# x2 transposed by the tensor engine in every block, instead of by 32x32 transposes and row-block moves

## The chip, the cores and the metric

One core of a Trainium2 chip runs the kernel. The metric is the device time of one execution in microseconds (us), lower is better. The engines are named as the profile names them: PE is TensorE (PEld its weight loads), DVE is VectorE, ACT is ScalarE, POOL is GpSimd, SP is the engine that issues the DMAs.

## The reference

Two sequences of 2048 tokens with 512 features each go through two residual stages, all in float32.

```python
x = x + attn(layernorm(x))        # layernorm: (x - mean) / sqrt(var + eps), no scale
x = x + ffn(layernorm(x))
def attn(x):                      # Wi, Wf, Wg, Wo: 512 x 512
    i = silu(x @ Wi) * sigmoid(-(x @ Wf));  a = sigmoid(x @ Wf)
    o = scan over time of h = a * h + i
    rms = o * rsqrt(mean(o * o) + eps)
    return (rms * g_norm_weight * silu(x @ Wg)) @ Wo
def ffn(x):                       # 8 experts of rank 16, the 2 with the highest logits count
    out = x @ W.T;  logits = x @ gate_w.T
    wmat = softmax weights of the top 2, normalised, times 16, zero elsewhere
    h = x @ A[e].T for every expert e
    return out + (h * wmat) @ B
```

The input of the second stage, the layernorm of the first stage's result, is called x2 here. Its products with W, A and gate_w need the features on the partitions, but it is made with the tokens on the partitions: x2 has to be transposed. That transpose is what is changed.

## The kernel before

**Tiling.** The 4096 tokens are cut into 8 blocks of 512 tokens; odd and even blocks are the two sequences. A block has 4 tiles of 128 tokens and 4 chunks of 128 features. Every product is made in three fp32r matmuls (high by high, low by high, high by low part, L839 to L841), so each operand has a high part, a rounded copy made on ACT (`x2T_h`), and a low part, the rest, made on DVE (`x2T_l`).

**Steps.** `flow` runs 8 program steps with (prev, now, nxt). "Step j" below is the step in which block j is `now`. In it PE makes block j's projections (chunk 0 to 3, each with f, i and g into `psum_f`, `psum_i`, `psum_g`, 12 matmuls each) and its attention output (`psum_m`, `wo`), and in between the second stage of the block before, `prev`: `expert_first` (logits, the low ranks and half of W) behind chunk 2, then, behind chunk 3, four small transposes of `hw` (L899) and `expert_second`. Steps 2 to 5 run in a hardware loop, the others are written out. Each engine has its own instruction stream, in the order of the code; semaphores do the rest, and an engine waits at its next instruction.

**What paces the projections.** A bank of a projection is used again by the next chunk: `psum_i` is free when DVE has multiplied it with its sigmoid (`silu_i`, L600), which waits for the sigmoid made on ACT (`put`, L446). So PE's f, i, g of chunk c + 1 wait for ACT and DVE at chunk c. The scan (L610) follows on DVE.

**x2 before the change.** At the end of step j DVE normalises block j's four tiles (`norm2_apply`, L729). In blocks 0 and 7 it writes them to `xn` as they are, and PE transposes each tile in four matmuls with the identity (`norm2_transposes`, L850) into a bank of PSUM; ACT copies the bank to `x2T_h` (`t2_hi`, L431) and DVE makes `x2T_l` (`t2_lo`, L595). For block 0 this lies in step 1, tiles 0 and 1 behind chunk 1's f and tiles 2 and 3 behind chunk 1's g. In blocks 1 to 6 DVE writes a normalised tile to `o` and transposes it in squares of 32 x 32 (L733); in the next step ACT moves the row blocks to their partitions (`x2_moves`, L423, 32 moves of 32 x 256 for a block, half of them around chunk 0's sigmoids and half around chunk 1's) into `stats_bc` and `outb`, used here as scratch (`moved`), and ACT and DVE make `x2T_h` and `x2T_l` from there in halves (`x2_hi` L427, `x2_lo` L590). `expert_first` waits for `x2T_l`.

**The first stage's norm.** The statistics of the next block's layernorm are made on DVE behind chunk 1 (`norm1_stats`, L554 on), sent through DRAM, and subtracted by POOL (`centre`, L351).

The functions that the change touches, and what calls them:

Of the kernel before, what the change touches and what calls it, by code (L numbers as in the profile page):

```python
# [33 lines left out]
def hgrn_lora_moe(nc, x_in, xT_in, gn_in, wproj_in, wo_in, wffn_in, wb_in, out):  # L34
# [5 lines left out]
    NT = 4  # L40
    TOK = NT * P
    NBLK = NSEQ * SEQ // TOK
    NK = D // P
# [8 lines left out]
    QF, QI, QG = range(3)  # L52
    SQ = 32
    NSQ = P // SQ
    MOVES = 2 * NSQ * NSQ

    x_v = x_in.rearrange("b (t n p) d -> b t p n d", n=NT, p=P)
    xT_v = xT_in.rearrange("b (k p) (t m) -> b t p k m", p=P, m=TOK)
# [4 lines left out]
    with ctx:  # L63
# [6 lines left out]
        def sem(name):  # L70
            return ctx.enter_context(nc.semaphore(name))
# [71 lines left out]
        def is_block(b, j):  # L143

            return b is not None and isinstance(b.j, int) and b.j == j

        def transposed_by_pe(b):


            return is_block(b, 0) or is_block(b, NBLK - 1)  # L150

        def bank_t2(b, n):

            return tp[1] if n % 2 else tp[0] if is_block(b, 0) else bank[QG]


        T1_FIRST = [tp[1], tp[0], main[0], main[1]]
# [1 line left out]
        def tile_of(featT, n):  # L159

            return featT[:, :, n * P:(n + 1) * P]

        def half_of(featT, i):

            return featT[:, :, i * TOK // 2:(i + 1) * TOK // 2]

        def by_chunk(psum):

# [31 lines left out]
        s_bn1, s_mv1, s_ve1, s_xn1 = sem("bn1_done"), sem("mv1_done"), sem("ve1_ready"), sem("xn1_ready")  # L200
        s_st0, s_stT = sem("stats1_zeroed"), sem("stats_transposed")
        s_cen, s_xnT = sem("xT_centred"), sem("xnT_ready")
        s_x2sq, s_x2mv = sem("x2_squares_transposed"), sem("x2_squares_moved")
        s_bn2, s_mv2, s_ve2, s_xn2 = sem("bn2_done"), sem("mv2_done"), sem("ve2_ready"), sem("xn2_ready")


# [5 lines left out]
        def flow(eng, step):  # L212
# [10 lines left out]

        LAST = Block(NBLK - 1, 1, NBLK // 2 - 1)


        moved = [ap.rearrange("p (k t) -> p k t", k=NK) for ap in (
            stats_bc[:, :, :, :].rearrange("p n s t -> p (n s t)"), outb[:, :, :].rearrange("p n d -> p (n d)"))]

        def out_tile(b, n):  # L230

# [162 lines left out]
        def _(act):  # L394
# [15 lines left out]
                act.wait_ge(s_xnT, NK * (b.j - 1) + k + 1)  # L410
                nc.scalar.activation(xnT_h[:, k, :], xT[:, k, :], ACT.Copy).then_inc(s_t1hi, 1)

            def x2_moves(b, i, groups):


                act.wait_ge(s_x2sq, NT * (b.j - 1) + (i + 1) * NT // 2)
                for q in groups:
                    for r in range(NSQ):
                        src = xn[q * SQ:(q + 1) * SQ, i * NT // 2:(i + 1) * NT // 2, :].rearrange(
                            "p n (k r t) -> p k r n t", r=NSQ, t=SQ)[:, :, r]  # L420
                        dst = moved[i][r * SQ:(r + 1) * SQ].rearrange(
                            "p k (n q t) -> p k n q t", q=NSQ, t=SQ)[:, :, :, q]
                        nc.scalar.activation(dst, src, ACT.Copy).then_inc(s_x2mv, 1)  # L423

            def x2_hi(b, i):
                act.wait_ge(s_x2mv, MOVES * (b.j - 1) + (i + 1) * MOVES // 2)
                nc.scalar.activation(half_of(x2T_h, i), moved[i], ACT.Copy).then_inc(s_t2hi, NT // 2)  # L427

            def t2_hi(b, n):
                act.wait_ge(s_t2, n + 1 + (0 if is_block(b, 0) else NT))  # L430
                nc.scalar.activation(tile_of(x2T_h, n), by_chunk(bank_t2(b, n)), ACT.Copy).then_inc(s_t2hi, 1)  # L431

            def forget(b, c):
# [61 lines left out]
            def step(prev, now, nxt):  # L495
                if prev is None:
                    split_weights(G1)
                    split_weights(G2)
                moves = prev is not None and not transposed_by_pe(prev)
                for c in range(NK):  # L500
                    forget(now, c)
                    if prev is None and c > 0:
                        split_weights((G_FFN0, G_WO, G_FFN1)[c - 1])
                    if moves and c < 2:
                        x2_moves(prev, c, (0, 1))
                    put(now, c)
                    if moves and c == 0:
                        x2_moves(prev, c, (2, 3))
                    if prev is None and c == 0:
                        split_weights(G3)  # L510
                    if prev is None and c == 3:
                        split_weights(G_B)
                    output_gate(now, c)
                    if prev is not None and c == 3:
                        hw_hi(prev)
                    if moves and c == 1:
                        x2_moves(prev, c, (2, 3))
                    if is_block(prev, 0) and c == 1:
                        t2_hi(prev, 2)
                        t2_hi(prev, 3)  # L520
                    square(now, c)
                    if is_block(prev, 0) and c == 0:
                        t2_hi(prev, 0)
                        t2_hi(prev, 1)
                    og_hi(now, c)
                    if moves and c < 2:
                        x2_hi(prev, c)
                    if prev is not None and c == 2:
                        expert_inputs(prev)
                if nxt is not None:  # L530
                    for k in range(NK):
                        t1_hi(now, nxt, k)
                if prev is not None:
                    act.wait_ge(s_hw, prev.j + 1)
# [6 lines left out]
        def _(dve):  # L541
# [40 lines left out]
            def t1_lo(b, k):  # L582
                dve.wait_ge(s_t1hi, NK * b.j + k + 1)
                nc.vector.tensor_tensor(xnT_l[:, k, :], xT[:, k, :], xnT_h[:, k, :].bitcast(F32),
                                        ALU.subtract).then_inc(s_t1lo, 1)

            def x2_lo(b, i):

                dve.wait_ge(s_t2hi, NT * b.j + (i + 1) * NT // 2)
                nc.vector.tensor_tensor(half_of(x2T_l, i), moved[i], half_of(x2T_h, i).bitcast(F32),  # L590
                                        ALU.subtract).then_inc(s_t2lo, NT // 2)

            def t2_lo(b, n):
                dve.wait_ge(s_t2hi, NT * b.j + n + 1)
# [117 lines left out]

            def norm2_apply(b, n):

                by_pe = transposed_by_pe(b)
                if n == 0:
                    if is_block(b, 0):
                        dve.wait_ge(s_wlo_pool, len(BY_POOL))
                    elif is_block(b, 1):
                        dve.wait_ge(s_t2, NT)  # L720
                    else:
                        dve.wait_ge(s_x2mv, MOVES * (b.j - 1))
                    if not by_pe:
                        dve.wait_ge(s_sq, NK * b.j + NK)
                elif not by_pe:
                    dve.wait_ge(s_x2sq, NT * (b.j - 1) + n)
                dve.wait_ge(s_rstd2, NT * b.j + n + 1)
                dst = xn[:, n, :] if by_pe else o[:, :]
                nc.vector.tensor_scalar(dst, x1[:, n, :], mv2[:, n, 0:1], rstd2[:, n:n + 1],  # L729
                                        ALU.subtract, ALU.mult).then_inc(s_xn2, 1)  # L730
                if not by_pe:
                    dve.wait_ge(s_xn2, NT * b.j + n + 1)
                    nc.vector.transpose(xn[:, n, :], o[:, :]).then_inc(s_x2sq, 1)  # L733

            nc.vector.memset(stats1[:, :], 0.0).then_inc(s_st0, 1)
            nc.vector.memset(carry[:, :, :], 0.0).then_inc(s_zero, 1)
# [33 lines left out]
            def step(prev, now, nxt):  # L770
# [3 lines left out]
                for c in range(NK):  # L774
                    silu_i(now, c)
                    if c == 2 and prev is not None and nxt is not None:
                        norm1_send(nxt)
                    scan(now, c)
                    if prev is not None and c == 3:
                        hw_lo(prev)  # L780
                    if is_block(prev, 0) and c == 1:
                        t2_lo(prev, 2)
                        t2_lo(prev, 3)
                    if prev is None and c == 0:
                        split_weights(G3)
                    gated(now, c)
                    if is_block(prev, 0) and c == 0:
                        t2_lo(prev, 0)
                        t2_lo(prev, 1)
                    og_lo(now, c)  # L790
                    if prev is not None and not transposed_by_pe(prev) and c < 2:
                        x2_lo(prev, c)
                    if c == 1 and nxt is not None:
                        norm1_stats(nxt)
                    if c == 2 and prev is not None:
                        expert_inputs(prev)
                    if c == 2 and prev is None:
                        norm1_send(nxt)
# [36 lines left out]
        def _(pe):  # L835
# [16 lines left out]

            def norm2_transposes(b, n):

                if n == 0 and is_block(b, 0):
                    pe.wait_ge(s_x1, NT)
                elif n == 1:
                    pe.wait_ge(s_ms, NSQ * (b.j + 1))
                elif n > 1:
                    pe.wait_ge(s_t2lo, NT * b.j + n - 1)  # L860
                transposes(b, n, bank_t2(b, n), s_xn2, s_t2)
# [109 lines left out]
            def step(prev, now, nxt):  # L971
# [1 line left out]
                projection(now, 0, QI)  # L973
                projection(now, 0, QG)
                projection(now, 1, QF)
                if is_block(prev, 0):
                    norm2_transposes(prev, 0)
                    norm2_transposes(prev, 1)
                projection(now, 1, QI)
                projection(now, 1, QG)  # L980
                if is_block(prev, 0):
                    norm2_transposes(prev, 2)
                    norm2_transposes(prev, 3)
                for q in range(3):
# [67 lines left out]
```

## Time and profile before

| | |
|---|---|
| runs of before, median of 3 | 559.64 us (558.13 to 560.25) |
| span of the profiled execution, first to last instruction | 554.3 us |
| PE busy in it | 523.1 us, 94% |
| DVE busy | 444.6 us, 80% |
| ACT busy | 245.7 us, 44% |
| POOL busy | 102.5 us, 18% |
| DMA | 61 GB/s over the span |

The time of the profiled execution itself was not taken apart from its span; against the median, 559.64 - 554.3 = 5.4 us lie outside the span. PE's matmuls are pipelined and their records overlap (a record of a 512-column matmul is about 0.40 us long, and the next starts 0.233 us after it), so PE's pace is read from starts, not from busy time. A share of busy time is a mean over the whole span; where PE waits is read from single steps.

### The profile page before, as it was taken

How to read it: one execution, taken by the hardware profiler on the slowest of the kernel's cores; microseconds unless marked ns; L12 is line 12 of the kernel's file. 1: busy time of each engine (PE TensorE's matmuls, PEld its weight loads, DVE VectorE, ACT ScalarE, POOL GpSimd, SP SyncE). 2: the span in 40 equal slices, each digit the busy share in tenths (PEclk: the TensorE clock that was granted, in tenths of full speed). 3: DMA queues.
4: the chain of work that ended last, by engine and by line, in shares of the span. 5: the costliest groups of instructions: out<-in, count | busy, mean ns of one | idle time of the engine just before them, and what ended most of it. 6: DMA issues, size and time to landing. Idle time of an engine off the chain costs nothing.

```text
span 554.3 us, 7449 instructions
## 1 busy us (share of the span) xinstructions
PE 523.1 (94%) x2598; PEld 444.0 (80%) x2598; DVE 444.6 (80%) x872; ACT 245.7 (44%) x504; POOL 102.5 (18%) x103
## 2 busy tenths in 40 slices
PE   8988799999997999989999899998999999999997
PEld 7867588898786987878879788788887888878887
DVE  7798999897489975899758997689866898577573
ACT  5643234322953239532594317923079321973020
POOL 3085520312003120031100321031200402000110
PEclk9998899999998999999999999998999999999999
DMA  7911040122101231012401024010140110000202
GB/s 265 330 51 39 0 152 2 40 76 91 61 3 38 77 111 42 1 39 76 151 0 38 0 76 151 0 38 27 50 153 0 39 45 32 2 0 2 76 2 76
DMA packets 15644, 33.96 MB, mean 61 GB/s; under 512 B 1664, under 2 KB 1664, under 8 KB 15488
## 3 DMA queue, kind: packets, MB, share of 16 engines
q1 hardware_dynamic: 15616, 33.61, 17.0%
q8 instruction: 15, 0.25, 0.2%
q14 instruction: 13, 0.11, 0.1%
HBM read 25.18 MB, written 8.42 MB: 61 GB/s over the span
## 4 chain that ended last, share of the span: by engine, by line
issue 48%; PE 29%; DVE 10%; POOL 7%; ACT 4%; DMA 1%; SPq 0%; POOLq 0%; DVEq 0%; ACTq 0%
PE psum_m L839 4%; PE psum_m L840 4%; PE psum_m L841 4%; POOL xT L351 4%; POOL rstd L388 2%; PE psum_f L839 1%; DVE o L610 1%; PE psum_i L839 1%; PE psum_i L841 1%; PE psum_f L841 1%; PE psum_i L840 1%; PE psum_f L840 1%; DVE value L605 1%; PE psum_t L839 1%; PE psum_t L840 1%
## 5 line engine op out<-in xcount | busy, mean ns | idle before, releaser
L839 PE MATMUL psum_i<-xnT_h,wproj_h 128*128 128x512 f32 x128 | 51.9, 405 | 10.9 <-DVE value L600 10.9
L839 PE MATMUL psum_m<-wffn_h,x2T_h 128*128 128x324 f32 x188 | 60.2, 320 | 0.0
L840 PE MATMUL psum_m<-wffn_l,x2T_h 128*128 128x324 f32 x188 | 59.4, 316 | 0.0
L841 PE MATMUL psum_m<-wffn_h,x2T_l 128*128 128x324 f32 x188 | 59.3, 315 | 0.0
L600 DVE TENSOR_TENSOR value<-psum_i,value 128x512 f32<-128x512 f32 x32 | 22.0, 688 | 43.3 <-ACT value L446 43.3
L839 PE MATMUL psum_f<-xnT_h,wproj_h 128*128 128x512 f32 (+1 forms) x132 | 51.5, 390 | 0.0
L840 PE MATMUL psum_i<-xnT_l,wproj_h 128*128 128x512 f32 x128 | 51.2, 400 | 0.0
L841 PE MATMUL psum_i<-xnT_h,wproj_l 128*128 128x512 f32 x128 | 51.2, 400 | 0.0
L841 PE MATMUL psum_f<-xnT_h,wproj_l 128*128 128x512 f32 (+1 forms) x132 | 51.2, 388 | 0.0
L840 PE MATMUL psum_f<-xnT_l,wproj_h 128*128 128x512 f32 (+1 forms) x132 | 51.1, 387 | 0.0
L839 PE MATMUL psum_g<-xnT_h,wproj_h 128*128 128x512 f32 x128 | 50.9, 397 | 0.0
L441 ACT ACTIVATE decay<-psum_f 128x512 f32<-128x512 f32 x32 | 18.8, 589 | 71.8 <-PE psum_f L841 71.6
L840 PE MATMUL psum_g<-xnT_l,wproj_h 128*128 128x512 f32 x128 | 50.6, 395 | 0.0
L841 PE MATMUL psum_g<-xnT_h,wproj_l 128*128 128x512 f32 x128 | 50.5, 394 | 0.0
L351 POOL TENSOR_TENSOR xT<-xT,stats_bc 128x512 f32<-128x512 f32 x28 | 37.8, 1380 | 37.6 <-DMA stats_bc<-stats_row 37.6
L610 DVE TENSOR_TENSOR_SCAN o<-decay,carry,value 128x512 f32<-128x512 f32 x32 | 42.3, 1322 | 1.1
L423 ACT ACTIVATE stats_bc<-xn 32x256 f32<-32x256 f32 x96 | 39.8, 414 | 2.2
L423 ACT ACTIVATE outb<-xn 32x256 f32<-32x256 f32 x96 | 39.8, 414 | 2.2
L839 PEld LDWEIGHTS psum_i<-xnT_h,wproj_h 128*128 128x128 f32 x128 | 24.4, 191 | 19.5 <-DVE value L600 13.9
L462 ACT ACTIVATE inject<-o 128x512 f32<-128x512 f32 x24 | 15.2, 633 | 55.3 <-DVE o L610 55.2
L839 PE MATMUL psum_m<-wo_h,ogT_h 128*128 128x512 f32 x96 | 39.0, 406 | 0.0
L840 PE MATMUL psum_m<-wo_l,ogT_h 128*128 128x512 f32 x96 | 38.4, 400 | 0.0
(174 smaller groups left out, 1294.1 us busy)
## 6 DMA issues: line engine op xcount, KB each, us to landing
x_seq<-in_x SPq DMA_DIRECT2D x7, 1024.0 KB, 5.3
xT<-in_xT SPq DMA_DIRECT2D x7, 1024.0 KB, 7.6
out<-outb SPq DMA_DIRECT2D x28, 256.0 KB, 2.0
stats_bc<-stats_row SPq DMA_DIRECT2D x7, 512.0 KB, 3.6
xn<-in_wffn SPq DMA_DIRECT2D x2, 648.0 KB, 5.0
x_seq<-in_x SPq DMA_DIRECT2D x4, 256.0 KB, 3.8
x<-in_wo SPq DMA_DIRECT2D x1, 1024.0 KB, 6.1
out<-x SPq DMA_DIRECT2D x4, 256.0 KB, 2.0
```

The costliest lines, as they stand in the source:

```text
L351: nc.gpsimd.tensor_tensor(part, part, stats_bc[:, :, 0, :], ALU.subtract).then_inc(s_cen, 1)
L388: nc.gpsimd.tensor_tensor(rstd2[:, n:n + 1], ve2[:, n:n + 1], minus_half[:, 0:1], ALU.pow).then_inc(s_rstd2, 1)
L423: nc.scalar.activation(dst, src, ACT.Copy).then_inc(s_x2mv, 1)
L441: nc.scalar.activation(decay[:, :], bank[QF][:, :], ACT.Sigmoid).then_inc(s_decay, 1)
L462: nc.scalar.activation(dst[:, :], o[:, :], ACT.Square).then_inc(s_sq, 1)
L600: nc.vector.tensor_tensor(value[:, :], bank[QI][:, :], value[:, :], ALU.mult).then_inc(s_u, 1)
L605: nc.vector.tensor_tensor(value[:, :], value[:, :], inject[:, :], ALU.mult).then_inc(s_v, 1)
L610: nc.vector.tensor_tensor_scan(o[:, :], decay[:, :], value[:, :], state, ALU.mult, ALU.add).then_inc(s_scan, 1)
L839: nc.tensor.matmul(dst, lh, rh, start=start and t == 0, stop=False)
L840: nc.tensor.matmul(dst, lh, rl, start=False, stop=False)
L841: last = nc.tensor.matmul(dst, ll, rh, start=False, stop=stop and t == len(terms) - 1)
```

## The change

Blocks 1 to 6 are treated as block 0 is: DVE writes the normalised tiles to `xn`, PE transposes them in the next step behind chunk 1's f and g, and `t2_hi` and `t2_lo` read the bank. The 32 x 32 transposes, the 32 moves, `x2_hi` and `x2_lo` go. Banks: `psum_t0` for even and `psum_t1` for odd tiles. Block 7, which has no next step, is as before. The core of the diff:

```diff
         def bank_t2(b, n):
-            return tp[1] if n % 2 else tp[0] if is_block(b, 0) else bank[QG]
+            return tp[1] if n % 2 else bank[QG] if is_block(b, NBLK - 1) else tp[0]
...
# ACT
             def t2_hi(b, n):
-                act.wait_ge(s_t2, n + 1 + (0 if is_block(b, 0) else NT))
+                act.wait_ge(s_t2, NT * b.j + n + 1)
...
                     forget(now, c)
-                    if moves and c < 2:
-                        x2_moves(prev, c, (0, 1))
                     put(now, c)
-                    if moves and c == 0:
-                        x2_moves(prev, c, (2, 3))
...
                     output_gate(now, c)
-                    if moves and c == 1:
-                        x2_moves(prev, c, (2, 3))
-                    if is_block(prev, 0) and c == 1:
+                    if prev is not None and c == 1:
                         t2_hi(prev, 2)
                         t2_hi(prev, 3)
                     square(now, c)
-                    if is_block(prev, 0) and c == 0:
+                    if prev is not None and c == 0:
                         t2_hi(prev, 0)
                         t2_hi(prev, 1)
                     og_hi(now, c)
-                    if moves and c < 2:
-                        x2_hi(prev, c)
...
# DVE
             def norm2_apply(b, n):
-                by_pe = transposed_by_pe(b)
                 if n == 0:
                     if is_block(b, 0):
                         dve.wait_ge(s_wlo_pool, len(BY_POOL))
-                    elif is_block(b, 1):
-                        dve.wait_ge(s_t2, NT)
                     else:
-                        dve.wait_ge(s_x2mv, MOVES * (b.j - 1))
-                    if not by_pe:
-                        dve.wait_ge(s_sq, NK * b.j + NK)
-                elif not by_pe:
-                    dve.wait_ge(s_x2sq, NT * (b.j - 1) + n)
+                        dve.wait_ge(s_t2, NT * b.j)
                 dve.wait_ge(s_rstd2, NT * b.j + n + 1)
-                dst = xn[:, n, :] if by_pe else o[:, :]
-                nc.vector.tensor_scalar(dst, x1[:, n, :], mv2[:, n, 0:1], rstd2[:, n:n + 1],
+                nc.vector.tensor_scalar(xn[:, n, :], x1[:, n, :], mv2[:, n, 0:1], rstd2[:, n:n + 1],
                                         ALU.subtract, ALU.mult).then_inc(s_xn2, 1)
-                if not by_pe:
-                    dve.wait_ge(s_xn2, NT * b.j + n + 1)
-                    nc.vector.transpose(xn[:, n, :], o[:, :]).then_inc(s_x2sq, 1)
...
                     scan(now, c)
-                    if is_block(prev, 0) and c == 1:
+                    if prev is not None and c == 1:
                         t2_lo(prev, 2)
                         t2_lo(prev, 3)
...
                     gated(now, c)
-                    if is_block(prev, 0) and c == 0:
+                    if prev is not None and c == 0:
                         t2_lo(prev, 0)
                         t2_lo(prev, 1)
                     og_lo(now, c)
-                    if prev is not None and not transposed_by_pe(prev) and c < 2:
-                        x2_lo(prev, c)
...
# PE
             def norm2_transposes(b, n):
-                if n == 0 and is_block(b, 0):
-                    pe.wait_ge(s_x1, NT)
+                if n == 0 and not is_block(b, NBLK - 1):
+                    pe.wait_ge(s_x1, NT * b.j + NT)
...
                 projection(now, 1, QF)
-                if is_block(prev, 0):
+                if prev is not None:
                     norm2_transposes(prev, 0)
                     norm2_transposes(prev, 1)
                 projection(now, 1, QI)
                 projection(now, 1, QG)
-                if is_block(prev, 0):
+                if prev is not None:
                     norm2_transposes(prev, 2)
                     norm2_transposes(prev, 3)
```

How the streams change is seen at two places. The first is PE's stream in the loop (steps 2 to 5), where chunk 1's f ends and chunk 1's i begins. Before:

```order
L841 MATMUL psum_f<-xnT_h,wproj_l 128x512
L839 MATMUL psum_i<-xnT_h,wproj_h 128x512
L840 MATMUL psum_i<-xnT_l,wproj_h 128x512
L841 MATMUL psum_i<-xnT_h,wproj_l 128x512
L839 MATMUL psum_i<-xnT_h,wproj_h 128x512
```

And the same place with the change (L781 to L783 are the three products there, L792 the transposes):

```order
L783 MATMUL psum_f<-xnT_h,wproj_l 128x512
L798 ISA
L790 REGISTER_ALU
L792 MATMUL psum_t0<-ident,xn 128x128 x4
L790 REGISTER_ALU
L792 MATMUL psum_t1<-ident,xn 128x128 x4
L781 MATMUL psum_i<-xnT_h,wproj_h 128x512
L782 MATMUL psum_i<-xnT_l,wproj_h 128x512
```

Eight transposes now stand between the two groups; eight more stand in the same way between chunk 1's g and chunk 2's f. The second place is ACT's stream in the loop, chunk 0 of a step: the sigmoids of f (decay, inject), of i (value) and of g (gate), the square and the copy of the gated output. Before:

```order
L441 ACTIVATE decay<-psum_f 128x512
L442 ACTIVATE inject<-psum_f 128x512
L416 ISA
L423 ACTIVATE stats_bc<-xn 32x8x32 x8
L446 ACTIVATE value<-psum_i 128x512
L423 ACTIVATE stats_bc<-xn 32x8x32 x8
L452 ACTIVATE gate<-psum_g 128x512
L462 ACTIVATE osum<-o 128x512
L468 ACTIVATE ogT_h<-gate 128x512
L426 ISA
L427 ACTIVATE x2T_h<-stats_bc 128x4x256
```

With the change:

```order
L411 ACTIVATE decay<-psum_f 128x512
L412 ACTIVATE inject<-psum_f 128x512
L416 ACTIVATE value<-psum_i 128x512
L422 ACTIVATE gate<-psum_g 128x512
L432 ACTIVATE osum<-o 128x512
L400 ISA
L401 ACTIVATE x2T_h<-psum_t0 128x4x128
L400 REGISTER_ALU
L401 ACTIVATE x2T_h<-psum_t1 128x4x128
L438 ACTIVATE ogT_h<-gate 128x512
```

The sixteen moves ahead of and behind the sigmoid of i are gone, and the two copies of the transposed tiles stand ahead of the copy of the gated output.

## Rows read from the trace of the kernel before

**Rows 1.** The page: busy us, share of the span, instructions.

```profile
PE 523.1 (94%) x2598; PEld 444.0 (80%) x2598; DVE 444.6 (80%) x872; ACT 245.7 (44%) x504; POOL 102.5 (18%) x103
```

**Rows 2.** Who waited for whom: us in total, times, longest us.

```profile
DVE value L600 <- ACT value L446: 43.3, 19, 3.7
PE psum_i L839 <- DVE value L600: 10.9, 7, 3.2
PE psum_t L899 <- DVE hw L661: 10.0, 5, 2.9
```

**Rows 3.** ACT in step 2, chunk 1, in time: start us, us, instruction.

```profile
147.98 3.48 ACT L423 ACTIVATE outb<-xn 32x256 f32<-32x256 f32 x8
151.48 0.60 ACT L446 ACTIVATE value<-psum_i 128x512 f32<-128x512 f32 x1
```

**Rows 4.** PE in step 2: first matmul of chunk 2's f, i and g.

```profile
148.65 0.39 PE L839 MATMUL psum_f<-xnT_h,wproj_h 128*128 128x512 f32 x1
...
152.86 0.50 PE L839 MATMUL psum_i<-xnT_h,wproj_h 128*128 128x512 f32 x1 [1.26 <-DVE value L600]
...
155.75 0.43 PE L839 MATMUL psum_g<-xnT_h,wproj_h 128*128 128x512 f32 x1
```

**Rows 5.** Stretches: steps 1, 2, 3, 2 to 6, 7 (from PE's first matmuls).

```profile
core 0: us, PE busy (x) PEld busy (x) DVE busy (x) ACT busy (x) POOL busy (x), PEclk, DMA share, GB/s
67.54:131.85 64.31, 64.31 (x329) 55.14 (x328) 58.21 (x122) 19.82 (x39) 12.19 (x13) 1.00 0.17 58
131.85:200.41 68.56, 64.44 (x314) 54.63 (x313) 55.51 (x109) 32.25 (x69) 10.56 (x11) 0.98 0.16 54
200.41:266.49 66.08, 63.10 (x314) 53.26 (x313) 53.51 (x107) 32.28 (x69) 10.32 (x10) 1.00 0.15 56
131.85:466.47 334.62, 318.31 (x1561) 269.19 (x1560) 271.25 (x537) 161.31 (x345) 52.66 (x50) 0.99 0.16 55
466.47:527.87 61.40, 60.08 (x301) 50.99 (x300) 42.80 (x88) 29.95 (x65) 3.70 (x5) 1.00 0.05 18
```

**Rows 6.** Stretches after two waits, and step 1's transposes; columns as above.

```profile
176.65:180.00 3.35, 2.96 (x12) 2.96 (x13) 3.25 (x6) 0.93 (x2) 0.00 (x0) 0.50 0.00 0
378.05:381.40 3.35, 3.35 (x15) 3.35 (x14) 3.25 (x6) 0.71 (x2) 0.00 (x0) 0.50 0.00 0
77.00:89.00 12.00, 12.00 (x62) 9.90 (x61) 10.98 (x18) 5.82 (x11) 0.34 (x1) 1.00 0.47 171
```

**Rows 7.** PE in step 1: transposes and first matmuls of i, g.

```profile
78.74 1.04 PE L850 MATMUL psum_t<-ident,xn 128*128 128x128 f32 x8
79.53 0.48 PE L839 MATMUL psum_i<-xnT_h,wproj_h 128*128 128x512 f32 x1
...
82.41 0.40 PE L839 MATMUL psum_g<-xnT_h,wproj_h 128*128 128x512 f32 x1
...
85.21 1.04 PE L850 MATMUL psum_t<-ident,xn 128*128 128x128 f32 x8
```

**Rows 8.** DVE and PE in step 1, and DVE in step 2 (last row).

```profile
82.00 1.28 DVE L595 TENSOR_TENSOR x2T_l<-psum_t,x2T_h 128x512 fp32r<-128x512 f32 x2
...
106.84 0.69 DVE L661 TENSOR_TENSOR hw<-h,wmat 128x512 f32<-128x512 f32 x1
...
109.93 0.60 PE L899 MATMUL psum_t<-ident,hw 128*128 128x128 f32 x4
...
175.30 1.69 DVE L661 TENSOR_TENSOR hw<-h,wmat 128x512 f32<-128x512 f32 x1
```

**Rows 9.** Groups by line: busy us, mean ns, idle ahead of it.

```profile
L733 DVE STREAM_TRANSPOSE xn<-o 128x512 f32<-128x512 f32 x24 | 17.1, 712 | 0.8
L423 ACT ACTIVATE outb<-xn 32x256 f32<-32x256 f32 x96 | 39.8, 414 | 2.2
...
L431 ACT ACTIVATE x2T_h<-psum_t 128x512 fp32r<-128x512 f32 x6 | 3.3, 594 | 4.1 <-PE psum_t L850 4.1
```

**Rows 10.** The transposes' records: ns min/median/max.

```profile
L850 PE MATMUL psum_t<-ident,xn x32: 270/272/329, 6.2 to 536.6; 128*128 128x128 f32 x32
```

More of the change, by code:

```diff
@@ L54, in hgrn_lora_moe @@
     NSQ = P // SQ
-    MOVES = 2 * NSQ * NSQ
     x_v = x_in.rearrange("b (t n p) d -> b t p n d", n=NT, p=P)
@@ L145, in is_block @@
             return b is not None and isinstance(b.j, int) and b.j == j
-        def transposed_by_pe(b):
-            return is_block(b, 0) or is_block(b, NBLK - 1)
         def bank_t2(b, n):
-            return tp[1] if n % 2 else tp[0] if is_block(b, 0) else bank[QG]
+            return tp[1] if n % 2 else bank[QG] if is_block(b, NBLK - 1) else tp[0]
         T1_FIRST = [tp[1], tp[0], main[0], main[1]]
@@ L161, in tile_of @@
             return featT[:, :, n * P:(n + 1) * P]
-        def half_of(featT, i):
-            return featT[:, :, i * TOK // 2:(i + 1) * TOK // 2]
         def by_chunk(psum):
@@ L202, in hgrn_lora_moe @@
         s_cen, s_xnT = sem("xT_centred"), sem("xnT_ready")
-        s_x2sq, s_x2mv = sem("x2_squares_transposed"), sem("x2_squares_moved")
         s_bn2, s_mv2, s_ve2, s_xn2 = sem("bn2_done"), sem("mv2_done"), sem("ve2_ready"), sem("xn2_ready")
@@ L224, in hgrn_lora_moe @@
         LAST = Block(NBLK - 1, 1, NBLK // 2 - 1)
-        moved = [ap.rearrange("p (k t) -> p k t", k=NK) for ap in (
-            stats_bc[:, :, :, :].rearrange("p n s t -> p (n s t)"), outb[:, :, :].rearrange("p n d -> p (n d)"))]
         def out_tile(b, n):
@@ L411, in t1_hi @@
                 nc.scalar.activation(xnT_h[:, k, :], xT[:, k, :], ACT.Copy).then_inc(s_t1hi, 1)
[L413 to L427, printed above, removed]
             def t2_hi(b, n):
-                act.wait_ge(s_t2, n + 1 + (0 if is_block(b, 0) else NT))
+                act.wait_ge(s_t2, NT * b.j + n + 1)
                 nc.scalar.activation(tile_of(x2T_h, n), by_chunk(bank_t2(b, n)), ACT.Copy).then_inc(s_t2hi, 1)
@@ L498, in step @@
                     split_weights(G2)
-                moves = prev is not None and not transposed_by_pe(prev)
                 for c in range(NK):
@@ L585, in t1_lo @@
                                         ALU.subtract).then_inc(s_t1lo, 1)
[L587 to L591, printed above, removed]
             def t2_lo(b, n):
```

## Prediction

> **What bounds the kernel now.** I read the page first, for the busiest engine: PE, 94% of the span, with DVE at 80% and ACT at 44% [rows 1]. Then the view of waits, for what PE waits for: 10.9 us at `psum_i` for DVE's product with the sigmoid (L600), and 10.0 us at the transposes of `hw` (L899) for DVE's L661 [rows 2]. The longest of the seven waits at `psum_i`, 3.2 us, lies in step 0, which the change doesn't touch; the other six, 7.7 us together, are one in each of steps 2 to 7, at chunk 2's i. DVE itself is not short of time there: the same view has it waiting 43.3 us for ACT's sigmoid of i. ACT's timeline in step 2 says why: the sigmoid of chunk 1's i (L446) starts at 151.48, when eight moves of 3.48 us together end [rows 3]; PE's group for chunk 2's i then starts at 152.86, after 1.26 us of idle time [rows 4]. So the moves, on an engine that is busy less than half of the time, hold PE through ACT's order.
>
> The third view is the table by step. Step 1 already transposes block 0's x2 on PE, at the places in the stream where the change puts it for the other blocks, and it makes the same projections, expert products and attention output as steps 2 to 6. It took 64.31 us, and PE was busy in all of it; step 2 took 68.56, step 3 66.08, steps 2 to 6 together 334.62 (66.92 each), step 7, which has no next block and ends where its own extra transposes begin, 61.40 [rows 5]. Step 1 is the measurement from which I argue: same work, PE transposes in, waits out.
>
> **The change part by part.**
>
> *Added on PE:* 16 transposes a block for six blocks. In step 1 eight of them start at 78.74 and the next matmul at 79.53: 0.79 us. The group behind them takes 2.88 (79.53 to 82.41) where an undisturbed one takes 2.80 (82.41 to 85.21), so eight cost 0.88, a block 1.76, six blocks 10.6 us, all of it on the path, since PE is what paces the step [rows 7]. The other bound is their recorded duration, 272 ns [rows 10]: if they ran one behind the other, 4.35 a block. I take the starts, which are the same instructions at the same place; the records overlap.
>
> The Trainium skill ("TensorE: Matmul & The Clock Gate", Part 4: PE-mode transpose) gives about 275 ns for a 128 x 128 transpose within a kernel. By it, as an estimate, six blocks would cost 16 x 6 x 0.275 = 26 us and the change would lose. The trace has that figure as the record's length (272 ns) but 98 ns from start to start.
>
> *Removed on ACT:* 32 moves of 414 ns a block [rows 9], 13.2 us, and the two copies of halves; added are four copies of 594 ns, 2.4 us. The windows agree: ACT is busy 32.25 us in step 2, 19.82 in step 1 [rows 5]. By itself worth nothing, ACT is not the bound; its worth is the wait at chunk 2's i. Step 2's f group lasts from 148.65 to 152.86, 4.21 instead of 2.80, and the i group behind it 2.89 (to 155.75) [rows 4]: 1.41 + 0.09 = 1.5 us a step, in steps 2 to 7.
>
> *Removed on DVE:* four 32 x 32 transposes a block of 712 ns [rows 9] at the end of a step, and the halves' low parts; added four low parts, two in 1.28 us [rows 8]. In step 1 DVE, busy 58.21 us of 64.31, still never held PE.
>
> *The wait for hw.* In steps 2 to 6 DVE's second half of the step (statistics, `expert_inputs`, hw) starts late because chunk 1's sigmoid and x2's low part were late. In step 1 hw starts at 106.84 and takes 0.69, and PE reaches L899 at 109.93: 2.4 us to spare [rows 8]. I take this wait as gone: 10.0 us of idle time. The bound on the other side is all of it kept.
>
> *The clock.* Behind two of the waits for hw, in steps 2 and 5, the granted clock was 0.50 for 3.35 us, that is 1.2 instead of 2.4 GHz, 1.7 us lost each time; through step 1's transposes it was 1.00 [rows 6]. PE ran without a pause there. With the waits gone I expect both falls to go.
>
> *New waits.* PE's first transposes wait for block j's x1 and xn, made by DVE before PE is far into the step; queued behind is chunk 1's i. The third tile's wait for the first tile's low part: in step 1 that is done at about 82.7 (half of the 1.28 us from 82.00), PE comes there at 85.21 [rows 7, 8], 2.5 us to spare. From step 2 on DVE comes to its first product of a step earlier than in step 1, which follows the long start with the weights, so the slack should not be smaller. On ACT the two copies stand ahead of `ogT_h` and the next f sigmoid, again as in step 1. The norm's wait for the earlier block's transposes is met half a step before. SP and POOL keep their order.
>
> **The sum.** Steps 2 to 6: 5 x 64.31 = 321.55 instead of 334.62, -13.1. Step 7 had the wait at chunk 2's i but none at L899: -1.5 + 1.76 = +0.3. Together -12.8, span 554.3 to 541.5. From the other side: idle time 7.7 + 10.0, some 0.25 us of slow start behind each of the eleven waits (from rows 4: 0.15 in the f group beyond the idle time, 0.09 in the next), 2.8, and two falls of the clock, 3.4, make 23.9 removed against 10.6 added: -13.3. I take -12.8. What lies around the span, 5.4 us if the profiled execution was like the median, stays: 559.64 - 12.8 = 546.8.
>
> **The rivals.** (a) *The wait for hw stays in part.* POOL's centring of the next block runs at that time, and DVE's hw took 1.69 us in step 2 against 0.69 in step 1 [rows 8]; the operations move relative to each other, and half of the 10.0 us could stay, with a fall of the clock: 553. Against it, step 1's 2.4 us of slack. Wholly kept, with both falls: 546.8 + 10.0 + 1.2 of slow starts + 3.4 = 561, slightly slower or no change. (b) *The transposes cost their records.* 4.35 a block instead of 1.76 adds 6 x 2.59 = 15.5: 562, slower; it decides from 3.9 us a block. Step 1's starts speak against it. (c) *The transposes pull the clock down.* Each pair of tiles on PE would be followed by a fall of 1.7 us as seen behind the waits: twelve of them, 20 us, 567, slower; the point is 7.5 falls. Step 1's two groups passed at 1.00 [rows 6].
>
> The same page of the Trainium skill says that the full clock doesn't engage for transposes. By that rule (c) would happen; step 1's granted clock doesn't bear it out.
>
> (d) *The moves did not hold PE* and only another wait takes over: then the transposes' 10.6 come on top of unchanged waits, 570. Step 1 speaks against it, as it has neither.
>
> **How the numbers follow.** The forecast, 546.8, has a chance of 0.88; its own range is 544.5 to 549.0: the runs of before lie 0.3% apart, and one fall of the clock more or less is 1.7. (a) in part has 0.06, (a) wholly 0.02, (b) 0.01, (c) 0.02, (d) 0.01. The range 544.5 to 550.5 takes in a little of (a). 0.5% is 2.8 us, about what a measurement of this kernel can tell from no change: faster than 556.8 are the forecast and (a) in part, 0.94; (a) wholly is split between same and slower: 0.02 and 0.04.
>
> **What would show it.** Right: steps 2 to 6 of about 64.3 us each with ACT busy some 20; no idle time of PE at chunk 2's i and none at L899; eight transposes every 0.8 us; a granted clock of 1.00 from step 1 on. Wrong: PE idle ahead of the transposes for xn or a low part, L899 still waiting for hw, a clock of 0.50 behind a group of transposes, or steps 2 to 6 unlike step 1, the one step on which nearly all of the sum rests.

## The result, and the profile after

| | before | changed |
|---|---|---|
| median | 559.54 us (558.13 to 560.25, 4 runs) | 543.76 us (542.91 to 544.85, 4 runs) |
| profiled execution: span | 554.3 us | 541.8 us |
| profiled execution: its own time | not recorded with the result; a copy with a span of 554.5 took 556.27 | 543.62 us |

The ratio is 0.9728, 95% interval 0.9698 to 0.9758. The forecast was 546.8 with a range of 544.5 to 550.5: the sign was right, the gain was 15.8 us where 12.8 were forecast, and the time lies 0.7 us below the range. The span of the changed kernel, 541.8, is within 0.3 of the 541.5 that the sum gave. So the sum held inside the span and the error lies in the step from the span to the time.

The page of the changed kernel, to be held against [rows 1] (engine, busy us, share of the span, instructions):

```profile
PE 527.7 (97%) x2694; PEld 452.5 (84%) x2694; DVE 429.7 (79%) x860; ACT 172.0 (32%) x324; POOL 102.2 (19%) x103
```

ACT lost 74 us of work and 180 instructions, PE got 96 instructions and 4.6 us more busy time, in a span that is 12.5 us shorter.

The table by step of the changed kernel, with the columns of [rows 5], cut at PE's first matmuls of steps 1, 2 and 3, for steps 2 to 6 together, and for step 7:

```profile
67.48:131.81 64.33, 64.33 (x329) 55.17 (x328) 57.90 (x121) 19.73 (x39) 12.45 (x13) 1.00 0.16 58
131.81:196.13 64.32, 64.32 (x329) 55.15 (x328) 52.23 (x106) 20.00 (x39) 10.53 (x11) 1.00 0.17 58
131.81:453.39 321.58, 321.58 (x1642) 275.72 (x1640) 260.09 (x530) 100.05 (x195) 52.73 (x51) 1.00 0.16 58
453.39:514.91 61.52, 61.52 (x318) 52.83 (x317) 39.38 (x82) 17.61 (x35) 3.10 (x5) 1.00 0.05 18
```

Step 2 has become step 1: 64.32 us, PE busy in all of it, ACT busy 20 us instead of 32, the clock at 1.00. Steps 2 to 6 take 321.58 where 334.62 stood; the forecast was 321.55.

The view of waits, PE's rows alone (us in total, times, longest):

```profile
PE psum_t L881 <- DVE osq_part L643: 3.9, 1, 3.9
PE psum_i L781 <- DVE value L555: 3.2, 1, 3.2
PE psum_f L909 <- POOL expert_no L324: 1.5, 1, 1.5
PE psum_t L792 <- DVE xn L698: 1.3, 1, 1.3
PE psum_g L792 <- DVE xn L676: 0.4, 1, 0.4
```

All but the last are in step 0 or ahead of it, the last is in the tail. The six waits at chunk 2's i and the five at the transposes of `hw` in [rows 2] are gone. The transposes cost what they did in step 1: in step 2 of the changed kernel eight start at 143.01, the next group at 143.80 and the one behind it at 146.69, so 0.79 + 0.09 us; in [rows 7] it was 0.79 + 0.08.

```profile
143.01 1.04 PE L792 MATMUL psum_t<-ident,xn 128*128 128x128 f32 x8
143.80 0.48 PE L781 MATMUL psum_i<-xnT_h,wproj_h 128*128 128x512 f32 x1
...
146.69 0.40 PE L781 MATMUL psum_g<-xnT_h,wproj_h 128*128 128x512 f32 x1
```

DVE's hw is done early, in step 2 of the changed kernel (start us, us, instruction):

```profile
170.90 0.69 DVE L616 TENSOR_TENSOR hw<-h,wmat 128x512 f32<-128x512 f32 x1
```

PE comes to its transposes of hw at 174.21, 2.6 us after hw is done, against 2.4 in step 1 [rows 8], and without a wait:

```profile
174.21 0.60 PE L841 MATMUL psum_t<-ident,hw 128*128 128x128 f32 x4
```

### The profile page after: what moved, and what is told of

Its sections match the earlier page's. It is cut to its first block, busy times and chain, and to the rows that moved or that the text cites. A ratio compares the mean times of both kernels' runs of the same rounds, so it can differ in the third digit from the quotient of the medians.

```text
span 541.8 us, 7419 instructions
## 1 busy us (share of the span) xinstructions
PE 527.7 (97%) x2694; PEld 452.5 (84%) x2694; DVE 429.7 (79%) x860; ACT 172.0 (32%) x324; POOL 102.2 (19%) x103
## 4 chain that ended last, share of the span: by engine, by line
PE 89%; DVE 7%; ACT 1%; DMA 1%; issue 1%; SPq 0%; DVEq 0%; ACTq 0%
PE psum_m L781 10%; PE psum_m L782 10%; PE psum_m L783 10%; PE psum_f L781 5%; PE psum_i L782 5%; PE psum_i L781 5%; PE psum_i L783 5%; PE psum_f L783 5%; PE psum_f L782 5%; PE psum_g L781 5%; PE psum_g L782 5%; PE psum_g L783 5%; PE psum_t L781 3%; PE psum_t L782 3%; PE psum_t L783 3%; PE psum_t L792 2%
## 5 line engine op out<-in xcount | busy, mean ns | idle before, releaser
L781 PE MATMUL psum_m<-wffn_h,x2T_h 128*128 128x324 f32 x188 | 59.0, 314 | 0.0
L782 PE MATMUL psum_m<-wffn_l,x2T_h 128*128 128x324 f32 x188 | 58.3, 310 | 0.0
L783 PE MATMUL psum_m<-wffn_h,x2T_l 128*128 128x324 f32 x188 | 58.2, 310 | 0.0
L781 PE MATMUL psum_i<-xnT_h,wproj_h 128*128 128x512 f32 x128 | 51.9, 405 | 3.2 <-DVE value L555 3.2
L781 PE MATMUL psum_f<-xnT_h,wproj_h 128*128 128x512 f32 (+1 forms) x132 | 52.0, 394 | 0.0
L783 PE MATMUL psum_i<-xnT_h,wproj_l 128*128 128x512 f32 x128 | 51.2, 400 | 0.0
L783 PE MATMUL psum_f<-xnT_h,wproj_l 128*128 128x512 f32 (+1 forms) x132 | 51.2, 388 | 0.0
L781 PE MATMUL psum_g<-xnT_h,wproj_h 128*128 128x512 f32 x128 | 50.6, 395 | 0.0
L783 PE MATMUL psum_g<-xnT_h,wproj_l 128*128 128x512 f32 x128 | 50.5, 395 | 0.0
L371 POOL TENSOR_TENSOR rr<-ms,minus_half 128x4 f32<-128x4 f32 x8 | 11.6, 1453 | 146.0 <-DVE ms L652 146.0
L781 PE MATMUL psum_m<-wo_h,ogT_h 128*128 128x512 f32 x96 | 38.9, 405 | 0.0
L422 ACT ACTIVATE gate<-psum_g 128x512 f32<-128x512 f32 x32 | 19.2, 599 | 62.0 <-PE psum_g L783 62.0
L783 PE MATMUL psum_m<-wo_h,ogT_l 128*128 128x512 f32 x96 | 38.4, 400 | 0.0
L374 POOL TENSOR_TENSOR rstd<-ve,minus_half 128x1 f32<-128x1 f32 x32 | 23.2, 725 | 70.0 <-DVE ve L666 70.0
```

Of the source, the lines that this page charges most:

```text
L371: nc.gpsimd.tensor_tensor(rr[:, :], ms[:, :], minus_half[:, :], ALU.pow).then_inc(s_rr, 1)
L374: nc.gpsimd.tensor_tensor(rstd2[:, n:n + 1], ve2[:, n:n + 1], minus_half[:, 0:1], ALU.pow).then_inc(s_rstd2, 1)
L422: nc.scalar.activation(gate[:, :], bank[QG][:, :], ACT.Sigmoid).then_inc(s_gate, 1)
L781: nc.tensor.matmul(dst, lh, rh, start=start and t == 0, stop=False)
L782: nc.tensor.matmul(dst, lh, rl, start=False, stop=False)
L783: last = nc.tensor.matmul(dst, ll, rh, start=False, stop=stop and t == len(terms) - 1)
```

## The experiments

**The kernel before, again, with the clock of each run.** No edit. It asks where the 3 us come from that the span does not show.

> The kernel before, unchanged, for the span and the granted clock of each of its runs. With the change every run lay 1.8 us above its span; the prediction took 5.4 us from the one profiled execution of before. Theory: 1.8 us lie around the span here too, the median run has a span of about 557.7, and its mean granted clock is lower than the 0.988 of the profiled execution by about 0.003 for each further fall of the clock behind a wait of PE (1.7 us each): two more falls in a median run. Rival one: spans stay at 554.3 and 5.4 us lie around them. Rival two: spans are longer at the same clock of 0.988, so the waits themselves were longer in the timed runs.

Measured: 556.43 us median of 12 runs (552.74 to 560.47); the runs of before beside them on that chip have a median of 557.66 (554.23 to 561.65, 35 runs); ratio 0.9982 (0.9951 to 1.0013). Every one of these 47 runs lies 1.76 to 1.86 us above its own span. So 1.8 us lie around the span and not 5.4; with the change it is the same (1.80 to 1.85 in the four runs of the result). Rival one is out: the spans reach from 550.9 to 559.8. What goes with them is the mean granted clock. The 75 runs of before on three chips that this run and two later ones list, by clock:

```
clock   runs  median us
0.994     1    552.74
0.991     4    554.36
0.988    15    555.77
0.985    16    556.75
0.982    15    558.54
0.979     6    559.44
```

The other 18 lie in between or at 0.978 and below (560.1 to 561.7). A fall of the clock of 3.35 us at 0.50 takes 0.003 from the mean over this span; a step of 0.003 goes with 0.9 to 1.8 us here, 1.3 in the mean from 0.994 to 0.979. The profiled execution of before stood at 0.988, which is four falls: the two of [rows 6], and two in step 0 (0.50 from 43.5 to 46.9 us and from 64.0 to 67.4). The two of [rows 6] come with the two longest of the five waits for hw, 2.87 and 2.02 us; the other three, of 1.65 to 1.76, have none in this execution:

```profile
177.04 1.12 PE L899 MATMUL psum_t<-ident,hw 128*128 128x128 f32 x4 [2.87 <-DVE hw L661]
376.84 0.66 PE L899 MATMUL psum_t<-ident,hw 128*128 128x128 f32 x4 [2.02 <-DVE hw L661]
```

Most runs stand lower than 0.988. The forecast of two more falls in a median run holds for the first four runs only if their 559.5 is read off this table (0.979 to 0.982, two to three more), as their own clocks are not on record; on this chip it is one more, since its median is 2 us lower. Rival two is not out for a part of it: runs with the same clock still differ by 3 us (0.988: 554.2 to 557.7 on this chip). A straight line through the 75 clocks and times gives 1.3 us for each 0.003 as well, and leaves a standard deviation of 1.0 us out of 2.0.

**PE's wait filled, first try.** Fourteen products of the identity ahead of the `hw` transposes in steps 2 to 6 of before:

```diff
+                if b is not LAST and not is_block(b, 0) and not is_block(b, NBLK - 2):
+                    pe.wait_ge(s_x1w, NT * b.j + NT)
+                    for _ in range(14):
+                        nc.tensor.matmul(main[0][:, 0:P], ident[:, :], ident[:, :], start=True, stop=True)
                 pe.wait_ge(s_hw, b.j + 1)
```

> The kernel before, with 14 matmuls of the identity (result not used) ahead of the four hw transposes in steps 2 to 6, so that PE works through most of its wait for hw; the wait stays, its idle time shrinks by about 1.5 us. Theory (the timed runs of before have more falls of the clock behind those waits than the profiled execution had): no falls from step 1 on, clock 0.994 in all runs, span near 554.3 - 3.4 = 551, time near 553, closer together than before's runs. Rival (falls are not tied to these waits, or the waits are longer in the timed runs): the clock stays at 0.98 to 0.99 and the time at 558 to 560.

Measured: 557.92 us (557.24 to 559.05, 12 runs), ratio 1.0002 (0.9983 to 1.0021), clock 0.988 to 0.994. The time missed the 553, by a fault of the experiment: a float32 product went out as two instructions, and the fillers lasted 3.1 us, longer than the waits they were to fill (start us, us, instruction; step 2 of this kernel).

```profile
173.71 3.29 PE L900 MATMUL psum_m<-ident 128*128 128x128 f32 x28
```

The other half came out: the runs lie within 1.8 us of one another, where before's on the same chip spread over 7.4, and the profile shows no fall from step 1 on. It does not tell the sum of the falls.

**PE's wait filled, second try.** The same with 7.

```diff
-                    for _ in range(14):
+                    for _ in range(7):
```

> As the kernel with 14 filler matmuls, now with 7. The 14 took 223 ns each, 3.1 us, longer than the wait they were to fill, so each of steps 2 to 6 became 1.15 us longer than in before; 7 take 1.6 us and fit into the shortest wait. Theory (the further falls of the clock in before follow the waits for hw): no falls from step 1 on in most runs, clock 0.99 or above, 5.8 us less than with 14: 552 to 553, which is before less its falls (about 5 in a median run, 2 of them in step 0). Rival (falls come from elsewhere): the clock as in before, 0.98 to 0.988, and 555 to 558.

Measured: 554.06 us (552.68 to 555.54, 12 runs) against 557.83 for before on that chip (554.32 to 560.99, 17 runs); ratio 0.9937 (0.9914 to 0.9959). The clock is 0.988 in four runs, 0.991 in one and 0.994 in seven. The wait for hw is down to 2.8 us in all, none longer than 1.0, and steps 2 to 6 keep the clock (columns as in [rows 5]):

```profile
132.78:465.10 332.32, 323.20 (x1632) 274.85 (x1631) 272.50 (x539) 161.63 (x345) 52.63 (x50) 1.00 0.16 56
```

The work of PE that is of any use can start no earlier than in before, since it waits for the same hw; only the pause is filled, and the kernel gains 3.8 us at the median and more than half of its scatter. That points to a further cost of these waits, beyond the idle time: the falls behind them. Their mean clock is 0.0076 above before's on that chip, which at 1.3 us for each 0.003 makes 3.3 us, an estimate; slow starts behind the five waits, put at 0.25 us each in the prediction, could be in the rest and weren't measured apart. The 552 to 553 expected was missed by 1 us. Where the falls of the four runs at 0.988 lie was not profiled.

**The transposes twice.** In the changed kernel, each group of four for blocks 1 to 6 made twice into the same bank:

```diff
+                if not is_block(b, 0) and not is_block(b, NBLK - 1):
+                    pe.wait_ge(s_xn2, NT * b.j + n + 1)
+                    for k in range(NK):
+                        nc.tensor.transpose(bank_t2(b, n)[:, k * P:(k + 1) * P], xn[:, n, k * P:(k + 1) * P], ident[:, :])
                 transposes(b, n, bank_t2(b, n), s_xn2, s_t2)
```

> The changed kernel with each group of four transposes of blocks 1 to 6 made twice into the same bank; 96 more transposes. Theory (98 ns from start to start, all on the path): 6 x 16 x 0.098 = 9.5 us more, 553.3, and a clock of 1.00 through them. Rival one (they cost their record of 272 ns): 26 us more, 570. Rival two (PE has slack in these steps and hides them): 543.8. Rival three (more transposes pull the clock down): falls behind them, 1.7 us each.

Measured: 554.98 us (554.25 to 556.11, 10 runs), span 552.1, 10.3 more than the changed kernel's. Steps 2 to 6 of this kernel, columns as above:

```profile
131.68:461.98 330.30, 330.30 (x1722) 284.44 (x1721) 260.07 (x530) 101.78 (x195) 52.67 (x51) 1.00 0.15 56
```

(330.30 - 321.58) / 5 = 1.74 us for 16 more transposes: 109 ns each, all of it on the path, at a clock of 1.00. The four groups of four in step 2 start at 142.87, 143.30, 143.74 and 144.17, 0.43 to 0.44 us apart, which is 109 ns for each transpose; the 98 of the expectation is too low. The first two:

```profile
142.87 0.60 PE L806 MATMUL psum_t<-ident,xn 128*128 128x128 f32 x4
143.30 0.60 PE L792 MATMUL psum_t<-ident,xn 128*128 128x128 f32 x4
```

The theory holds in that they are priced by their starts and lie on the path; the record of 272 ns, no cost at all, and a fall of the clock are out. The time grew by more than the span, 11.2 us at the median: five of the ten runs lie 2.1 to 3.3 us above their span instead of 1.8, and why is open. By the Trainium skill ("TensorE: Matmul & The Clock Gate", Part 4: PE-mode transpose) a transpose took about 275 ns in one kernel, and the full clock does not engage for transposes. Here the record's length is close to that (272 ns) but is not the price, and eight or sixteen transposes between matmuls passed at the full clock; a longer run of transposes was not made.

**The moves back on ACT.** The changed kernel, with the 32 moves of a block at their old places in ACT's stream, to scratch that nothing reads. The 32 x 32 transposes on DVE stay out.

```diff
                     forget(now, c)
+                    if moves and c < 2:
+                        x2_moves(prev, c, (0, 1))
                     put(now, c)
+                    if moves and c == 0:
+                        x2_moves(prev, c, (2, 3))
...
                     output_gate(now, c)
+                    if moves and c == 1:
+                        x2_moves(prev, c, (2, 3))
                     if prev is not None and c == 1:
                         t2_hi(prev, 2)
```

> The changed kernel, with the 32 moves of each of blocks 1 to 6 put back on ACT at their old places, from xn to scratch that nothing reads; PE still transposes. Theory (ACT's order holds PE): PE waits again. Chunk 2's i is reached 1.8 us later than before because of the transposes, so that wait may be covered, but the copies of tiles 2 and 3 come behind sixteen moves at about 24 us into the step, so DVE's gate product of chunk 1 is late and PE waits at chunk 2's g, 1 to 2 us a step, and hw is late again by 1 to 3 us in steps 2 to 6: 553 to 566. Rival (the gain came from the 32 x 32 transposes taken off DVE, not from ACT): 543.8 to 546, no wait of PE.

Measured: 556.34 us (555.64 to 558.29, 10 runs), span 553.8. PE's only row of waits that the changed kernel has not, and ACT's stream in step 2 that leads to it:

```profile
PE psum_g L805 <- DVE gate L594: 9.5, 6, 1.6
```

```profile
151.91 3.48 ACT L412 ACTIVATE outb<-xn 32x256 f32<-32x256 f32 x8
155.42 1.08 ACT L416 ACTIVATE x2T_h<-psum_t 128x512 fp32r<-128x512 f32 x2
```

DVE's gate product, behind its two low parts, and PE:

```profile
157.25 0.68 DVE L594 TENSOR_TENSOR gate<-psum_g,gate 128x512 f32<-128x512 f32 x1
...
157.99 0.51 PE L805 MATMUL psum_g<-xnT_h,wproj_h 128*128 128x512 f32 x1 [1.56 <-DVE gate L594]
```

As expected, the wait moved from chunk 2's i to chunk 2's g, since the copies of tiles 2 and 3 stand behind the moves, DVE's low parts behind the copies, and its gate product (157.25) behind those. Steps 2 to 6 grew by (331.46 - 321.58) / 5 = 1.98 us each (132.12 to 463.58 of this trace). So the moves at these places hold PE without the 32 x 32 transposes; whether by their place or by their work, the next run asks. These six waits of up to 1.6 us did not pull the clock down as some of before's waits did: it is 1.00 over steps 2 to 6 of this trace, and the runs lie within 2.7 us of one another. The second half of the expectation failed: hw was not late, PE has no wait there.

**The moves spread.** The kernel before, with the same 32 moves a block, cut into pieces of one to seven and laid where ACT was idle, the last ones and the second `x2_hi` in chunk 2; the second `x2_lo` behind the scan of chunk 2. No transposes on PE in steps 2 to 7. On ACT (the second argument is the half, the third its moves, 0 to 15; AHEAD is half 0, 0 to 3, then half 0, 11 to 14, then half 1, 5 to 8):

```diff
                     forget(now, c)
-                    if moves and c < 2:
-                        x2_moves(prev, c, (0, 1))
+                    if moves and c < 3:
+                        x2_moves(prev, *AHEAD[c])
                     put(now, c)
-                    if moves and c == 0:
-                        x2_moves(prev, c, (2, 3))
+                    if moves and c == 0:
+                        x2_moves(prev, 0, range(4, 9))
+                    if moves and c == 1:
+                        x2_moves(prev, 0, range(15, 16))
+                        x2_hi(prev, 0)
+                        x2_moves(prev, 1, range(0, 2))
+                    if moves and c == 2:
+                        x2_moves(prev, 1, range(9, 16))
+                        x2_hi(prev, 1)
...
                     square(now, c)
+                    if moves and c == 0:
+                        x2_moves(prev, 0, range(9, 11))
+                    if moves and c == 1:
+                        x2_moves(prev, 1, range(2, 5))
```

> The kernel before, its 32 moves kept, but spread over the idle time of ACT in chunks 0 to 2, so that none stands for long ahead of a sigmoid that PE waits for; no transposes on PE in steps 2 to 7. Theory (ACT's order and not the moves themselves held PE): no wait at chunk 2's i, and none of the 10.6 us for PE's transposes. DVE's second low part comes behind the scan of chunk 2, so expert_first may wait for it and hw may still be late by 0 to 2.5 us in steps 2 to 6: 534 to 549. Rival (the moves cost PE whatever their order): 556 or more.

Measured: 542.52 us (541.28 to 543.05, 4 runs), ratio 0.9728 (0.9686 to 0.977): 2.2 us below the changed kernel on the same chip (544.73, the last run of this section), with the moves and the 32 x 32 transposes in place. The waits at chunk 2's i and for hw are gone; the one that takes their place is the one foreseen, `expert_first` for the second half of x2's low part:

```profile
PE psum_m L851 <- DVE x2T_l L599: 7.3, 6, 1.5
```

**The statistics earlier.** As the last, and `norm1_stats` of the next block behind chunk 0 instead of chunk 1 in steps 2 to 6:

```diff
-                    if c == 1 and nxt is not None:
+                    if c == (0 if moves else 1) and nxt is not None:
                         norm1_stats(nxt)
```

> As the kernel with the moves spread, and the statistics of the next block's first norm (3.3 us on DVE) made behind chunk 0 instead of chunk 1, so that DVE has x2's low part and hw done earlier. Theory: no wait of PE from step 1 on but for some tenths at expert_first; steps 2 to 6 of 62.6 us (64.3 less 1.76), span 541.8 - 10.6 = 531, time 533 to 536: faster than both kernels. Rival: DVE, held by the statistics ahead of chunk 1's product, makes chunk 2's i wait again: 540 or more.

Measured: 539.45 us (538.29 to 541.17, 5 runs), ratio 0.967 (0.9635 to 0.9705). Faster than both kernels, but 3.5 us short of the upper end of the theory: the wait for the low part fell from 7.3 to 4.4 us in all and did not go.

**High and low part tile by tile.** As the last, with `x2_hi` and `x2_lo` made for each tile (128 x 512) instead of each half (128 x 1024), so that `expert_first` can begin its third tile when that tile is ready.

```diff
-                nc.scalar.activation(half_of(x2T_h, i), moved[i], ACT.Copy).then_inc(s_t2hi, NT // 2)
+                for m in range(NT // 2):
+                    nc.scalar.activation(tile_of(x2T_h, i * NT // 2 + m), tile_of(moved[i], m), ACT.Copy).then_inc(s_t2hi, 1)
```

> As the kernel with the moves spread and the statistics made early, where expert_first's third tile waited 0.7 to 0.9 us in steps 2 to 6 and 0.26 in step 7 for the second half of x2's low part. Here the high and low parts are made tile by tile (128 x 512 each) instead of by halves, so the third tile's low part is ready about 1 us earlier. Theory: that wait goes, 4 to 5 us less, 535, PE without idle time from step 1 on. Rival: four operations instead of two add their fixed time on ACT and DVE and the wait stays: 539 or more.

Measured: 534.46 us (532.88 to 535.55, 6 runs), ratio 0.9597 (0.9559 to 0.9635). Steps 2 to 6 of this kernel, columns as above:

```profile
134.67:447.57 312.90, 312.90 (x1562) 267.40 (x1560) 269.38 (x551) 165.03 (x355) 55.45 (x51) 1.00 0.16 59
```

62.58 us a step, PE busy in all of it: the changed kernel's 64.32 less the 1.76 of the transposes is 62.56. ACT works 33 us a step here, as in before, and DVE does the 32 x 32 transposes, as in before.

**The changed kernel again.** No edit, on the chip of the spread kernels.

> The changed kernel, unchanged, on a chip with many runs beside it. Theory: PE has no wait from step 1 on, so no fall of the clock there; spans of 541 to 543, time 1.8 us above them, clock 0.993 or 0.994 in all runs, 543.8 with a scatter of 2 us, where before scatters by 8 us. Against before's median of this chip, 557 to 558, a ratio of 0.975. Rival: the clock also falls with the change in some runs, and the scatter is as wide as before's.

Measured: 544.73 us (543.29 to 545.81, 6 runs) against 557.83 (17 runs of before), ratio 0.9771 (0.9739 to 0.9804): a gain of 13.1 us here, not 15.8 (before is 1.7 us faster than next to the result, the changed kernel 1.0 us slower). The scatter is 2.5 us against 6.7. The clock was not 0.993 or more in all runs, as the theory had it: three runs stand at 0.987, with 544.69 to 545.81. Their falls weren't profiled, so it is open where they lie; the two profiled executions of the changed kernel (0.994 and 0.993) have theirs in step 0.

## Why the prediction was right in the span and wrong in the time

*Right: that step 1 stands for steps 2 to 6.* 64.32 us a step for the 64.31 used. The terms in it came out: the transposes at 0.88 for eight, no wait at chunk 2's i, none for hw, a clock of 1.00. Twice the transposes doubled their price, so it was on the path in full. One reading was off without touching the sum: the "98 ns from start to start" is 0.79 / 8, but the matmul behind the eighth transpose starts 0.03 us after it; the transposes start 109 ns apart, and 0.88 / 8 is 110.

*Right: that ACT's order was what held PE.* With the moves back at their places PE waited again, though at chunk 2's g, and though DVE's transposes stayed out; with the moves spread, PE's waits at chunk 2's i and for hw went, though DVE's transposes stayed in. None of the rivals (a) to (d) took place.

*Small: step 7 and the tail.* Step 7 took +0.12 us (61.40 to 61.52) instead of +0.3. What lies behind step 7 grew from 26.4 us (554.3 - 527.87) to 26.9 (541.8 - 514.91), which the sum had at nothing. The two partly cancel, so that the span came out within 0.3 us is in that part luck.

*Wrong: "What lies around the span, 5.4 us if the profiled execution was like the median, stays".* The condition was false. Around the span lie 1.8 us. The profiled execution of before must then have taken some 556.1, and it was 3.5 us faster than the median run. I put the whole of the distance between a profiled span and a median into a constant, and a constant cannot be gained. The runs of before differ in their span, and most of that goes with their granted clock: more falls than the two of [rows 6] behind PE's waits. In the four runs of the result the changed kernel stands at 0.993 or 0.994, so beyond about two falls none is left there; in three of the six later runs it stands at 0.987. So the step that failed is the 5.4 us held constant: 1.8 of it is, and the other some 3.5 us are time inside the spans of ordinary runs. The term of the clock, 3.4 us in the profiled execution, is the one that was most likely mis-sized, by up to 3.5 in a median run of the first four. With 1.8 around the span the sum would have given 541.5 + 1.8 = 543.3. That the waits for hw cause a good part of the falls is shown by the fillers, which took the mean clock from 0.984 to 0.992 and 3.8 us off the median by filling that pause alone; that all of the 3.5 is falls is not shown, as runs at one clock still differ by 3 us.

*Part of it is the draw.* The four runs of before next to the result lie at 558.1 to 560.3. Of the 75 listed on three chips, from 552.3 to 561.7 with a median of 557.4, 37% are as slow as that. Where the changed kernel was run again, the gain was 13.1 us, near the 12.8 forecast. A kernel with waits of this length has a spread of 1.7%, and three runs don't fix its median; the range should have held the sum with 1.8 us around the span as well as with 5.4.

## What to carry to other kernels

Where a kernel has one stage in the new form already, that stage is the best measurement of the change: take its whole length rather than a sum of parts. An engine that is busy half of the time can still hold the one that is busy nearly all of it, through the place of a long group in its stream; before moving work to the busy engine, try to lay it into the pauses of the idle one. Here that gained 15 us against before where the move gained 13 on the same chip, and 22 with two further changes of order and grain. And a profiled span is one draw: get the distance from span to time from runs that have both, and treat the rest of the distance to the median as something that varies and can be gained.

## What the runs showed of the hardware that was not expected

- A program on one core, with nothing else changed, took between 552.3 and 561.7 us (75 runs), with mean granted clocks from 0.994 down to 0.974; the changed kernel, those with fillers and those with the moves back or spread stayed within 3 us each and at 0.987 or above. Among these are kernels whose PE still waits up to 1.6 us in each of six steps, so not every wait brings the falls; the fillers tie them to the waits for hw, of 1.65 to 2.87 us in the profiled execution.
- A product of the 128 x 128 float32 identity goes out as two instructions, 28 for 14, 112 ns from one to the next; a transpose of the same size is one, at 109 ns.
